# The penalty rows of the second attention: built by GpSimd in four operations, no longer by VectorE in two

## The chip, the cores and the metric

One core of a Trainium2 chip runs the whole kernel, two transformer blocks on a batch of 8 sequences of 512 tokens and 128 features. The metric is the device time in microseconds. Five engines work side by side, each on its own list of instructions in order: TensorE (PE, matrix products into PSUM), VectorE (DVE), ScalarE (ACT), GpSimd (POOL) and SyncE (SP, which issues DMAs). They meet only at semaphores: an instruction raises one when it is done, and `wait_ge` stops an engine's whole list until a count is reached.

## The reference, cut to what matters

The kernel computes x + attention + feed-forward twice, each on the layer norm of x. The change lies in the second attention, whose scores have a penalty added, the same for all 16 heads:

```python
g = sigmoid(hidden @ Wg + bg)                       # one gate per token
Z_I = g;  Z_J = swapaxes(g, 1, 2)                   # of the query (row), of the key (column)
res = (1 - Z_I) * maximum(1 - Z_I - Z_J, 0) + Z_I * minimum(1 - Z_I + Z_J, 1)
scope = clip((s - 2) ** (1 - g) + 2 - abs(i - j), 1e-32, 1)
log_pen = log(maximum(res * scope, 1e-32))
probs = softmax(q @ k.T / sqrt(HEAD_DIM) + log_pen[:, None])
```

s is 512. For each sequence the penalty is a 512x512 matrix; it is computed as four blocks n of 128 query rows, 32 blocks in all.

## The kernel before, in words

**Stages.** Layer norm and projections of the first block, its attention (to about 390 us), its output and expert sum (to about 465), norm and projections of the second block, the second attention (some 540 to 1070 us), then the shared and routed experts.

**The second attention** runs over 32 iterations G = 4b + g, sequence b (0 to 7) and group g of four heads (0 to 3). An iteration has 8 pairs p (0 to 7). For each pair TensorE computes the scores for the row maxima two iterations ahead (`score_max`, L1463), the scores proper with the logarithm of the penalty added by further matrix products (`score`, L1499 and L1511), and for every second pair the weighted values (`weigh`, L1545). VectorE takes the row maxima (`maxima`, L1107), ScalarE the exponentials (L836). The scores and the maxima share three pairs of PSUM banks in turn (`RING`): the scores of pair p need the maximum of pair p - 1 taken, the products of the next maximum need an exponential done. One further bank, `misc` (`m0`), is used for one small job after the other: `fill`, `turn_context`, `turn_maxima`, `turn_penalty`. The order of everything on every engine is written out by hand, by the constants at the top of the file (`GENERIC`, `NORM`, `ROWS_AT`, `ROWS_OUT`).

**One block n of the penalty** goes through these hands. ScalarE writes three 128x512 f32 tiles, `penalty_part` "u", "t" and "s": `pw[0]` (L729), `pw[1]` (L732), `pw[2]` (L736), each with a count on `pens_ok`. VectorE's `penalty_rows(n)` makes of them min(pw[2], 1) * (pw[0] + z - pw[1]) in two operations, L1072 and L1076, writes `pw[3]` and raises `penq_ok`. TensorE transposes `pw[3]` into the `misc` bank (`turn_penalty`, L1390, `pent_ps`). VectorE writes the bank to `penalty` with a lower bound (`penalty_out`, L1084), ScalarE takes the logarithm (L744) and its half-precision part `lp_hi` (L751), GpSimd the remainder `lp_lo` (`penalty_log_lo`, L599), and SP copies both halves to where TensorE reads them (`fold_logs`) at the end of a sequence.

**When.** Blocks 0 to 4 are made before iteration 0, block n = G + 5 in iteration G (0 to 26): its rows behind the maximum of pair 2 on VectorE, its transposes behind pair 5 on TensorE (`GENERIC`, L50), its way out at pair 6 on VectorE. ScalarE computes "u" of the next block, n + 1, at pair 5, and waits there for `penq_ok` of block n, then "t" and "s" at pairs 6 and 7; the logarithm of block n at pair 7 and `lp_hi` at pair 0 of the next iteration.

**GpSimd's list in the second attention**, per iteration G: `penalty_log_lo(G + 4)` (L599, waits for `lp_hi`); `add_context(G - 1)` (L592, waits for VectorE's `normalise`, pair 4); `rows_lo(b)` where g is 1 (L530); `next_stream(b + 1)` where g is 3 and b is below 7 (L541, L518, L524); `send_rows` in iterations 5 to 10 and from 12 on where g is 0 or 1 (two copies, L558 and L559, and four scatters, L562); `split_expert` in iterations 6, 9, 12, 15, 18, 21, 24 and 27 (L571, L573, L575). In that order, and each to its end before the next.

The definitions of these on GpSimd and VectorE and their callers are printed below.

Of the kernel before, what the change touches and what calls it, by code (L numbers as in the profile page):

```python
# [7 lines left out]
ALU = mybir.AluOpType  # L8
# [9 lines left out]
NT = B * S // P  # L18
KB = S // P
# [31 lines left out]
ROWS_AT, ROWS_OUT = 2, 6  # L51
# [20 lines left out]
class Chain:  # L72
# [5 lines left out]
    def link(self, ins):  # L78
        self.k += 1
        ins.then_inc(self.sem, 1)  # L80
        self.eng.wait_ge(self.sem, self.k)
# [28 lines left out]
def scatter_at(G):  # L110

    if 5 <= G <= 10:
        return (G - 5) // 2, (G - 5) % 2
    if G >= 12 and G % 4 < 2:
        return G // 4, G % 4
    return None
# [24 lines left out]
def program(nc, io, out):  # L141
    ctx = ExitStack()
    with ctx:
        def sb(name, shape, dt=F32):
            return ctx.enter_context(nc.sbuf_tensor(name, shape, dt))

        def sem(name):
            return ctx.enter_context(nc.semaphore(name))
# [40 lines left out]
        pw = sb("pw", [P, 4, S])  # L189
# [48 lines left out]
        zc = big[:, 7936:8160].rearrange("p (i t) -> p i t", i=7)  # L238
# [21 lines left out]
        pool_chain = sem("chain_gpsimd")  # L260
# [211 lines left out]
        def _(pool):  # L472
            chain = Chain(pool, pool_chain)
            link = chain.link
            gp = nc.gpsimd
# [26 lines left out]
            a = A[0]  # L502
# [23 lines left out]
            def rows_lo(b):  # L526
                cols = slice(b * S, (b + 1) * S)
                pool.wait_ge(xnT_ok[1], b + 1)
                pool.wait_ge(x_hi_ok, b + 1)
                gp.tensor_tensor(xsplit[:, 1, cols], xnT[:, cols], xsplit[:, 0, cols], ALU.subtract  # L530
                                 ).then_inc(x_lo_ok, 1)
# [13 lines left out]
            def next_stream(b):  # L545
                rows_out(b)
                for t in range(KB):
                    residual(KB * b + t)
                value_bias(b)

            def send_rows(b, c):
                if b == 0 and c == 0:
                    pool.wait_ge(routed, 1)
                if c == 1:
                    pool.wait_ge(d_scat[b % 2], 128 * (b // 2) + 64)
                tiles_of = slice(KB * b, KB * b + KB)
                chain.k += 1
                gp.tensor_copy(stage[:, b % 2, :, D], gate[:, c, tiles_of]).then_inc(pool_chain, 1)  # L558
                link(gp.tensor_copy(stage[:, b % 2, :, D + 1].bitcast(I32), dest[:, c, tiles_of]))  # L559
                for t in range(KB):  # L560
                    n = KB * b + t
                    gp.indirect_dma_start(rows.ap(), bass.IndirectOffsetOnAxis(ap=sidx[:, c, n:n + 1], axis=0),  # L562
                                          stage[:, b % 2, t, :], None).then_inc(d_scat[b % 2], 16)

            def split_expert(e):
                pool.wait_ge(d_raw, 32 * (e + 1))
                if e > 0:
                    pool.wait_ge(d_split, 16 * e)
                else:
                    pool.wait_ge(routed, 1)  # L570
                link(gp.tensor_scalar(w_raw[:, :, :], w_raw[:, :, :], W_SCALE, None, ALU.mult))  # L571
                whole = w_rows[:, 0:2 * F].rearrange("p (n f) -> p n f", f=P)
                gp.tensor_copy(w_out[:, :, 0, :], whole).then_inc(split_ok, 1)  # L573
                pool.wait_ge(split_ok, 2 * e + 1)
                gp.tensor_tensor(w_out[:, :, 1, :], whole, w_out[:, :, 0, :], ALU.subtract).then_inc(split_ok, 1)  # L575
# [9 lines left out]
            a = A[1]  # L585

            def add_context(G):
                b, g = divmod(G, NG)
                pool.wait_ge(a["norm_ok"], G + 1)
                pool.wait_ge(xup_ok, (KB + 1) * (b + 1))  # L590
                dst = x[:, KB * b:KB * b + KB, g * HG * HD:(g + 1) * HG * HD]
                gp.tensor_tensor(dst, dst, ctx_t[:, G % 2].rearrange("p q j d -> p q (j d)"), ALU.add).then_inc(xadd_ok, 1)  # L592

            def penalty_log_lo(n):
                at = slice(n % KB * P, (n % KB + 1) * P)
                pool.wait_ge(a["lphi_ok"], n + 1)
                if n >= KB:
                    pool.wait_ge(a["folded"], 64 * (n // KB))
                gp.tensor_tensor(lp_lo[:, :, at], lnf[:, :, at], lp_hi[:, :, at], ALU.subtract).then_inc(a["lplo_ok"], 1)  # L599

            for n in range(KB):
                penalty_log_lo(n)
            for G in range(GT):
                b, g = divmod(G, NG)
                if b + 1 < B:
                    penalty_log_lo(KB * (b + 1) + g)
                if G > 0:
                    add_context(G - 1)
                if g == 1:
                    rows_lo(b)  # L610
                if b + 1 < B and g == NG - 1:
                    next_stream(b + 1)
                if scatter_at(G) is not None:
                    send_rows(*scatter_at(G))
                if G in SPLIT_AT:
                    split_expert(SPLIT_AT.index(G))
# [293 lines left out]
        def _(dve):  # L910
            chain = Chain(dve, chained)
            link = chain.link
# [138 lines left out]
            def attention_vector(l):  # L1051
                a = A[l]
# [17 lines left out]
                def penalty_rows(n):  # L1070
                    dve.wait_ge(a["pens_ok"], 3 * n + 3)
                    link(vec.scalar_tensor_tensor(pw[:, 0, :], pw[:, 0, :], zc[:, 1, n:n + 1], pw[:, 1, :],  # L1072
                                                  ALU.add, ALU.subtract))
                    if n > 0:
                        dve.wait_ge(a["pent_ps"], n)
                    vec.scalar_tensor_tensor(pw[:, 3, :], pw[:, 2, :], 1.0, pw[:, 0, :], ALU.min, ALU.mult  # L1076
                                             ).then_inc(a["penq_ok"], 1)
# [37 lines left out]
                def normalise(G):  # L1115
                    b, g = divmod(G, NG)
                    dve.wait_ge(a["avt_ps"], G + 1)
                    ps = m0[:, :].rearrange("p (q j c) -> p q j c", q=KB, j=HG)
                    link(vec.reciprocal(rec[:, :, :], ps[:, :, :, HD]))  # L1119
                    ratio = rec[:, :, :].unsqueeze(3).broadcast_to((P, KB, HG, HD))  # L1120
                    if l == 0:
                        cols = slice(g * HG * HD, (g + 1) * HG * HD)
                        dst = context[:, KB * b:KB * b + KB, cols].rearrange("p q (j d) -> p q j d", j=HG)
                    else:
                        if G >= 2:
                            dve.wait_ge(xadd_ok, G - 1)
                        dst = ctx_t[:, G % 2]
                    vec.tensor_tensor(dst, ps[:, :, :, 0:HD], ratio, ALU.mult).then_inc(a["norm_ok"], 1)  # L1128
# [27 lines left out]
                def after_maxima(b, g, p):  # L1156
                    G = NG * b + g
                    if p == NORM[l] and G > 0:
                        normalise(G - 1)
                    n = KB * (b + 1) + g + 1  # L1160
                    if l == 1 and p == ROWS_AT and n < NT:
                        penalty_rows(n)
                    if l == 1 and p == ROWS_OUT and n < NT:
                        penalty_out(n)
                    at = divmod(NI[l] * G + p - 1, NI[l])
                    if G > 0 and p == 0 or p - 1 in GENERIC[l]:
                        what = generic(l, *divmod(at[0], NG), GENERIC[l].get(at[1], ""))
                        if what is None:
                            pass
                        elif what[0] in ("q", "k"):  # L1170
                            part_lo(what[1], "qk".index(what[0]), m0[:, :])
                        elif what[0] == "counts":
                            gates(0, "shares")
                    what = ({(GT - NG, 1): "best", (GT - NG, 4): "second", (GT - NG + 1, 1): "mask"} if l == 0 else
                            {(0, 1): "shifted", (0, 5): "softmax", (1, 1): "best", (1, 5): "second", (2, 1): "scan",
                             (3, 7): "ranks", (4, 1): "slots", (4, 3): "choice0", (4, 5): "choice1", (4, 7): "owners"}
                            ).get((G, p))
                    if what:
                        gates(l, what)
# [605 lines left out]
```

## Time and profile before

| | us |
|---|---|
| median of 3 runs | 1282.46 |
| lowest, highest | 1281.97, 1285.47 |
| the profiled execution | 1277.41 |
| its span, first to last instruction | 1275.7 |

The page of the profile gives busy times by engine: a share of the span is an average over stages with different limits. `L1072 DVE ...` is line 1072 of the kernel on VectorE; `pw<-pw,big` is what it writes and what it reads; in brackets behind a row of a timeline stands how long the engine had been idle before, and what released it. PEclk is TensorE's granted clock as a share of full speed: 1.00 is 2.4 GHz and 0.50 is 1.2 GHz.

### The profile page before, as it was taken

What the parts mean: (1) busy time and instruction counts of PE and PEld (TensorE: products, weight loads), DVE (VectorE), ACT (ScalarE), POOL (GpSimd) and SP (SyncE); (2) the same over time, 40 slices, a digit from 0 to 9 for tenths busy, and PEclk for the clock granted to TensorE, in tenths of its full rate; (3) what the DMA queues carried; (4) which work ended last, traced back from release to release, by engine and by line L of the source; (5) the groups of instructions that cost most, each with busy time, mean ns of one, the idle gap of its engine ahead of it and who ended that gap; (6) DMA issues with size and microseconds to landing.
All of it is one profiled execution on the core that took longest, in us unless ns stands there. A gap on an engine that the chain in (4) does not pass through costs nothing.

```text
span 1275.7 us, 23130 instructions
## 1 busy us (share of the span) xinstructions
PE 1085.3 (85%) x8386; PEld 458.5 (36%) x8386; DVE 908.6 (71%) x1414; ACT 769.0 (60%) x1134; POOL 421.3 (33%) x627
## 2 busy tenths in 40 slices
PE   3678888888878976487989999999998999999995
PEld 1423333323323434222222222222322223677764
DVE  4467767777663884687788888888888752677777
ACT  1136656666553113465767777878877667677764
POOL 2013323333321002101226456355446340144453
PEclk9569989999988996558989999999999999999999
DMA  6931051110100003010212223132223113022216
GB/s 157 206 52 59 10 52 60 59 60 27 34 2 1 0 1 115 1 34 1 59 57 77 78 82 100 43 100 76 76 67 109 35 51 141 22 68 68 69 55 198
DMA packets 95420, 81.68 MB, mean 64 GB/s; under 512 B 21072, under 2 KB 87888, under 8 KB 95312
## 3 DMA queue, kind: packets, MB, share of 16 engines
q1 hardware_dynamic: 76304, 70.12, 20.1%
q0 software_dynamic: 4352, 8.99, 2.1%
q10 hardware_dynamic: 14656, 1.11, 1.2%
q8 instruction: 70, 1.15, 0.4%
q14 instruction: 38, 0.31, 0.1%
HBM read 37.84 MB, written 33.69 MB: 56 GB/s over the span
## 4 chain that ended last, share of the span: by engine, by line
PE 65%; DVE 25%; issue 4%; ACT 3%; ACTq 1%; DMA 1%; POOL 0%; DVEq 0%; POOLq 0%
PE av L1545 14%; DVE mx L1107 14%; PE ring L1511 8%; PE ring L1463 6%; PE ring L1499 5%; PE ring L1635 4%; PE ring L1702 4%; PE misc L1407 3%; PE ring L1711 3%; PE ring L1723 2%; PE misc L1364 2%; PE av L1350 2%; PE misc L1390 2%; DVE parts L1058 2%; DVE pw L1072 2%
## 5 line engine op out<-in xcount | busy, mean ns | idle before, releaser
L1107 DVE TENSOR_REDUCE mx<-ring 128x2 f32<-128x1024 f32 (+2 forms) x448 | 503.5, 1145 | 149.9 <-PE ring L1463 147.6
L836 ACT ACTIVATE probs<-ring 128x1024 f32<-128x1024 f32 (+1 forms) x448 | 427.7, 963 | 248.0 <-PE ring L1511 134.1
L1545 PE MATMUL av<-probs,wx 128*32 128x512 f32 (+3 forms) x2048 | 242.8, 559 | 3.0 <-ACT av_s L706 1.9
L1499 PE MATMUL ring<-qst,kst 32*128 32x512 f16 (+3 forms) x1024 | 173.4, 358 | 76.6 <-DVE mx L1107 71.7
L512 POOL TENSOR_SCALAR_AFFINE_SELECT probs<-probs 128x256 f32<-128x256 f32 x256 | 101.7, 410 | 283.6 <-ACT probs L836 280.3
L1463 PE MATMUL ring<-kst,qst 32*128 32x128 f16 (+3 forms) x1408 | 171.1, 312 | 3.8 <-DVE mx L1107 3.5
L1511 PE MATMUL ring<-lp,fold 128*64 128x512 f16 x1024 | 167.7, 409 | 0.0
L1463 PEld LDWEIGHTS ring<-kst,qst 32*128 32x128 f16 x1408 | 52.1, 94 | 211.6 <-issue 160.9
L621 POOL DMA_INDIRECT routed_y<-pw,probs x72 | 69.8, 970 | 99.8 <-DVE pw L1299 97.7
L599 POOL TENSOR_TENSOR big<-big,lp_hi 128x512 f16<-128x512 f32 x32 | 40.0, 1250 | 161.3 <-ACT lp_hi L751 161.3
L1499 PEld LDWEIGHTS ring<-qst,kst 32*128 32x128 f16 x1024 | 43.5, 92 | 132.9 <-DVE mx L1107 114.6
L1119 DVE RECIPROCAL rec<-misc 128x16 f32<-128x16 f32 x64 | 16.1, 252 | 89.5 <-PE misc L1407 89.5
L1545 PEld LDWEIGHTS av<-probs,wx 128*32 128x32 f32 x2048 | 44.6, 110 | 91.9 <-issue 68.6
L562 POOL DMA_INDIRECT slot_rows<-w_rows,stats x64 | 63.2, 988 | 19.1 <-issue 14.6
L592 POOL TENSOR_TENSOR x<-x,big 128x128 f32<-128x128 f32 x32 | 14.5, 454 | 163.4 <-DVE big L1128 163.4
L884 ACT ACTIVATE pw<-ring 128x512 f32<-128x512 f32 x72 | 43.0, 598 | 31.0 <-PE ring L1702 31.0
L1702 PE MATMUL ring<-wx,pw 128*128 x216 | 58.4, 379 | 2.0 <-DVE pw L1284 2.0
L1723 PE MATMUL ring<-wx,probs 128*128 x288 | 59.3, 273 | 0.8 <-DVE probs L1289 0.8
L1244 DVE SCALAR_TENSOR_TENSOR lp<-ring,nb,lp 128x512 f32<-128x512 f32 x64 | 48.0, 751 | 16.5 <-PE ring L1635 10.9
L1511 PEld LDWEIGHTS ring<-lp,fold 128*64 128x64 f16 x1024 | 36.9, 110 | 62.4 <-issue 62.4
L541 POOL TENSOR_SCALAR w_rows<-x,lnw 128x128 f32<-128x128 f32 x32 | 25.2, 797 | 102.4 <-DVE probs L947 102.4
L1635 PE MATMUL ring<-wx,big 128*128 128x512 f32 (+1 forms) x128 | 58.6, 601 | 0.0
(213 smaller groups left out, 1584.6 us busy)
## 6 DMA issues: line engine op xcount, KB each, us to landing
qk_parts<-parts SPq DMA_DIRECT2D x48, 256.0 KB, 2.7
qst<-qk_parts SPq DMA_DIRECT2D x64, 128.0 KB, 2.5
kst<-qk_parts SPq DMA_DIRECT2D x64, 128.0 KB, 2.6
probs<-slot_rows SPq DMA_DIRECT2D x36, 130.0 KB
slot_rows<-w_rows SPq DMA_DIRECT2D x1, 4644.0 KB, 29.2
lp<-lp_hi SPq DMA_DIRECT2D x16, 256.0 KB, 3.7
lp<-big SPq DMA_DIRECT2D x16, 256.0 KB, 4.4
weight_halves<-big SPq DMA_DIRECT2D x8, 512.0 KB
```

The source lines that it names most:

```text
L512: last = gp.affine_select(out=t, in_=t, compare_op=ALU.is_ge, fill=0.0, base=0, pattern=[[0, 2], [1, P]], channel_multiplier=-1)
L562: gp.indirect_dma_start(rows.ap(), bass.IndirectOffsetOnAxis(ap=sidx[:, c, n:n + 1], axis=0), stage[:, b % 2, t, :], None).then_inc(d_scat ...
L621: gp.indirect_dma_start(routed_y.ap(), bass.IndirectOffsetOnAxis(ap=slot_x[:, k % (2 * SLOT_PAIRS), D + 1:D + 2].bitcast(I32), axis=0), sl ...
L836: nc.scalar.activation(dst, src, ACT.Exp, scale=1.0 / (QK_SCALE * QK_SCALE)).then_inc(a["exp_ok"], 1)
L1107: vec.tensor_reduce(dst, src, AX.X, ALU.max).then_inc(a["m_ok"], 1)
L1463: return mm(pair[:, h, to], qst[rows[h], i, q], kst[rows[h], i, k], **flags)
L1499: return mm(pair[:, h, to], kst[rows[h], i, k], qst[rows[h], i, q], **flags)
L1511: mm(pair[64 * half:64 * half + 64, h, :], fold[:, :], lp[:, b % 2, half, kb, :], start=False, stop=True).then_inc(a["s_ps"], 1)
L1545: mm(av[32 * j:32 * j + 32, q:q + width], vexp[:, b % 2, kb, HG * g + j, :], t[:, h, at:at + width], start=quad == 0, stop=quad == NI[l] / ...
L1635: mm(banks[e % 4], ewT[:, e, :], xnT[:, bass.ds(b * S, S)], start=True, stop=True).then_inc(ff_ps, 1)
L1702: last = mm(banks[k % 2], slot_xT[:, k % 4, hx, :], w_blocks[:, bass.ds(first_of[k], FC), hw, :], start=(i == 0), stop=(i == 2))
L1723: last = mm(to[:, 0:2 * D], tile_split[:, k % 3, 0, c * P:(c + 1) * P], both, start=(c == 0), stop=(c == FC - 1))
```

## The change

GpSimd gets its own `penalty_rows(n)`, called behind `penalty_log_lo` in every iteration G from 0 to 26, for block n = G + 5. VectorE no longer calls its own there; the first five blocks, before iteration 0, are still made by VectorE. GpSimd has four operations where VectorE had two: the lower tile's minimum with 1 and the subtraction, then, behind a wait for both, the addition of the column z, and behind a wait for that the product. `pool_chain` is the semaphore with which GpSimd waits for its own operations (`link` raises it and waits at once; `chain.k` is its count).

```diff
             def penalty_log_lo(n):
...
+            def penalty_rows(n):
+                pool.wait_ge(a["pens_ok"], 3 * n + 3)
+                chain.k += 2
+                gp.tensor_scalar(pw[:, 2, :], pw[:, 2, :], 1.0, None, ALU.min).then_inc(pool_chain, 1)
+                gp.tensor_tensor(pw[:, 0, :], pw[:, 0, :], pw[:, 1, :], ALU.subtract).then_inc(pool_chain, 1)
+                pool.wait_ge(pool_chain, chain.k)
+                link(gp.tensor_scalar(pw[:, 0, :], pw[:, 0, :], zc[:, 1, n:n + 1], None, ALU.add))
+                pool.wait_ge(a["pent_ps"], n)
+                gp.tensor_tensor(pw[:, 3, :], pw[:, 0, :], pw[:, 2, :], ALU.mult).then_inc(a["penq_ok"], 1)
+
             for n in range(KB):
                 penalty_log_lo(n)
             for G in range(GT):
                 b, g = divmod(G, NG)
                 if b + 1 < B:
                     penalty_log_lo(KB * (b + 1) + g)
+                if KB * (b + 1) + g + 1 < NT:
+                    penalty_rows(KB * (b + 1) + g + 1)
                 if G > 0:
                     add_context(G - 1)
...
                     n = KB * (b + 1) + g + 1
-                    if l == 1 and p == ROWS_AT and n < NT:
-                        penalty_rows(n)
                     if l == 1 and p == ROWS_OUT and n < NT:
                         penalty_out(n)
```

## Rows read from the trace of the kernel before

Starts are in us from the start of the span. Each group is one view.

**Rows 1.** Page, part 1: busy us (share of span) xinstructions.
```profile
PE 1085.3 (85%) x8386; PEld 458.5 (36%) x8386; DVE 908.6 (71%) x1414; ACT 769.0 (60%) x1134; POOL 421.3 (33%) x627
```

**Rows 2.** Page, part 4: the chain of waits by engine, share of the span.
```profile
PE 65%; DVE 25%; issue 4%; ACT 3%; ACTq 1%; DMA 1%; POOL 0%; DVEq 0%; POOLq 0%
```

**Rows 3.** Windows, 840 to 900 us: each engine's busy us, granted clock, DMA.
```profile
840.00:900.00 60.00, 58.92 (x442) 17.74 (x442) 48.87 (x55) 49.58 (x64) 28.03 (x33) 0.97 0.31 91
```

**Rows 4.** Timeline, PE: turn_penalty of iterations 5 and 26; start, us, instruction.
```profile
663.92 0.66 PE L1390 MATMUL misc<-ident,pw 128*128 128x128 f32 x4
...
997.79 0.66 PE L1390 MATMUL misc<-ident,pw 128*128 128x128 f32 x4
```

**Rows 5.** Timeline, all engines, an undisturbed stretch (iterations 18, 19): start, us, instruction.
```profile
866.32 1.15 POOL L599 TENSOR_TENSOR big<-big,lp_hi 128x512 f16<-128x512 f32 x1 [1.88 <-ACT lp_hi L751]
...
868.36 0.69 DVE L1076 SCALAR_TENSOR_TENSOR pw<-pw 128x512 f32<-128x512 f32 x1
...
868.46 0.39 PE L1463 MATMUL ring<-kst,qst 32*128 32x512 f16 x2
...
868.97 1.22 DVE L1107 TENSOR_REDUCE mx<-ring 128x2 f32<-128x1024 f32 x1
...
872.99 0.66 PE L1390 MATMUL misc<-ident,pw 128*128 128x128 f32 x4
...
881.08 1.16 POOL L599 TENSOR_TENSOR big<-big,lp_hi 128x512 f16<-128x512 f32 x1 [2.33 <-ACT lp_hi L751]
...
887.66 0.66 PE L1390 MATMUL misc<-ident,pw 128*128 128x128 f32 x4
```

**Rows 6.** Timeline, all engines, iteration 10, with idle time and releaser in brackets.
```profile
740.35 2.51 DVE L1076 SCALAR_TENSOR_TENSOR pw<-pw 128x512 f32<-128x512 f32 x1
...
742.26 1.60 POOL L599 TENSOR_TENSOR big<-big,lp_hi 128x512 f16<-128x512 f32 x1
...
744.04 0.39 PE L1499 MATMUL ring<-qst,kst 32*128 32x512 f16 x2 [2.31 <-DVE mx L1107]
```

**Rows 7.** Windows, 742 to 748 us (columns as in rows 3).
```profile
742.00:744.00 2.00, 0.00 (x0) 0.00 (x0) 2.00 (x3) 0.00 (x0) 1.87 (x2) 1.00 0.45 174
...
746.00:748.00 2.00, 2.00 (x12) 0.30 (x8) 0.77 (x1) 0.08 (x1) 1.46 (x4) 0.50 0.25 72
```

**Rows 8.** Groups by line and shape, DVE: xcount | busy us, mean ns | idle before.
```profile
L1076 DVE SCALAR_TENSOR_TENSOR pw<-pw 128x512 f32<-128x512 f32 x32 | 32.6, 1018 | 1.1
...
L1072 DVE SCALAR_TENSOR_TENSOR pw<-pw,big 128x512 f32<-128x512 f32 x32 | 32.3, 1010 | 1.1 <-ACT pw L736 1.1
```

**Rows 9.** Timeline, PE, iteration 1.
```profile
581.58 0.61 PE L1499 MATMUL ring<-qst,kst 32*128 32x512 f16 x2 [0.67 <-DVE mx L1107]
```

**Rows 10.** Groups by line and shape, POOL (columns as in rows 8).
```profile
L541 POOL TENSOR_SCALAR w_rows<-x,lnw 128x128 f32<-128x128 f32 x32 | 25.2, 797 | 102.4 <-DVE probs L947 102.4
...
L571 POOL TENSOR_SCALAR w_rows<-w_rows 128x1024 f32<-128x1024 f32 x8 | 22.4, 2801 | 0.1
...
L592 POOL TENSOR_TENSOR x<-x,big 128x128 f32<-128x128 f32 x32 | 14.5, 454 | 163.4 <-DVE big L1128 163.4
...
L518 POOL TENSOR_SCALAR x<-x,lnw 128x128 f32<-128x128 f32 x32 | 14.0, 452 | 0.8
...
L524 POOL TENSOR_TENSOR x<-x,bvr 128x512 f32<-128x512 f32 x8 | 10.2, 1273 | 0.7
...
L573 POOL CAST big<-w_rows 128x1024 f16<-128x1024 f32 x8 | 8.3, 1038 | 0.5
```

**Rows 11.** Timeline, POOL, iterations 6 and 7.
```profile
678.26 0.19 POOL L558 COPY w_rows<-stats 128x4 f32<-128x4 f32 x1
...
689.81 1.60 POOL L599 TENSOR_TENSOR big<-big,lp_hi 128x512 f16<-128x512 f32 x1
...
695.23 3.15 POOL L541 TENSOR_SCALAR w_rows<-x,lnw 128x128 f32<-128x128 f32 x4
...
707.05 1.17 POOL L599 TENSOR_TENSOR big<-big,lp_hi 128x512 f16<-128x512 f32 x1
```

## The prediction, made before the result was known

> **What bounds the kernel now.** I read the page's busy times first: PE 85%, DVE 71%, POOL 33% of the span [rows 1]. The kernel as a whole is TensorE's, and GpSimd looks idle. The chain of waits says where that is not the whole truth: PE holds 65% of it and DVE 25% [rows 2], so VectorE ends waits here and there. The windows then locate the stage the change touches. In 840 to 900 us, in the middle of the second attention, PE is busy 58.9 of 60 us at a granted clock of 0.97, DVE 48.9 and POOL 28.0 [rows 3]. So there is almost no room to win on TensorE in an undisturbed stretch, and work is moved from an engine that is 81% busy to one that is 47% busy.
>
> I count time in this stage by the start of `turn_penalty`, the transposes of L1390, because TensorE waits there for the rows (`penq_ok`). Iteration G (0 to 31) turns block n = G+5. Iterations 5 and 26 turn at 663.92 and 997.79 us, 21 steps in 333.87 us [rows 4]. An undisturbed step, 872.99 to 887.66, is 14.7 us [rows 5]. 21 of those would be 308.7, so 25 us go into something else. It is seven long steps, those that end in iterations 7, 8, 10, 13, 16, 22 and 25, some 3.6 us too long each; iteration 10 is the sample [rows 6]. The seven are those behind an iteration in which GpSimd had two or three long jobs and is still at work when VectorE comes to the rows.
>
> What happens there: L1076 takes 2.51 us where it takes 0.69 in an undisturbed iteration, it runs beside GpSimd's `split_expert` and L599, and L599 takes 1.60 for 1.16 [rows 5, 6]. TensorE then stands 2.31 us for the maxima behind it (744.04), and from 746 to 748 the granted clock is 0.50, the lower of its two levels (1.2 GHz), against 1.00 before; that makes up the rest of the 3.6 us [rows 6, 7]. The Trainium skill, page "SBUF — State Buffer", section "SBUF: two separate sides", says that a DVE instruction with two SBUF inputs and a GpSimd one that reads SBUF exclude each other for the whole instruction. By that rule the removal of L1072 and L1076 ends all seven collisions; the trace agrees with 2.51 against 0.69 us.
>
> **What goes.** 27 times L1072 and L1076 leave VectorE (n = 5 to 31); the first five blocks stay. All 32 take 32.6 + 32.3 us, 2.03 a block [rows 8]; 27 of 32 are 55 us, so VectorE's busy time falls to about 854.
> In an undisturbed iteration this is worth almost nothing: L1076 ends at 869.05, while the scores of the next maximum end at 868.46 + 0.39 = 868.85 and that maximum starts at 868.97 [rows 5]. At most 0.1 us of 1.43 is exposed; TensorE's own stream covers the rest.
> In the collisions the whole 25 us goes, if nothing else is late there.
> In iterations 0 to 4 the gating operations crowd VectorE. In iteration 1 TensorE waits 0.67 us for the maximum right behind the rows [rows 9]; in the others the longer waits are ahead of the rows and not theirs. I take 2 us for the five, between 0 and 5 x 1.43 = 7.
>
> **What comes.** 108 instructions on GpSimd, four a block. Two are subtraction and multiplication of two 128x512 f32 tiles: L524 is such a one, 1.27 us each [rows 10]. Two are tensor_scalar on 128x512. The trace has no such shape. By L571 (1024 columns, one constant, 2.80 us) it is 1.40. By L518 (128 columns, two pointer scalars, 0.45 us, the same as the two-input L592 of 128 columns, whose kind grows to L524's 1.27 for 512) it is about 1.3. By L541 (128 columns, subtract and multiply, 0.80 us) it is 2.6, with the same 0.18 us fixed as between L592 and L524, and by the cast L573 (1024 columns, 1.04) it is 0.52 [rows 10]. I take 1.43, just above both, because L571 is nearest in form (in place, f32, one operation). So r = 2 x 1.27 + 2 x 1.43 + two waits in the chain and the signal to TensorE, some 0.1 each = 5.6 us, between 3.8 and 8.0. POOL's busy time rises by 27 x 5.4 = 146 us, to about 567.
>
> Where it stands is what matters. GpSimd's program for iteration G is: L599, which waits for ScalarE's `lp_hi` of pair 0; the four new operations; add_context; then rows_lo, next_stream, send_rows, split_expert where they are due. TensorE's turn waits for the fourth operation, at pair 5, and with it everything in TensorE's order behind it, and ScalarE's next "u" (L729) with its exponentials. In iteration 18 L599 starts at 866.32 and the turn at 872.99: 6.67 us are there. L599 (1.1, pipelined) and r make 6.7. So an undisturbed iteration just fits or is 0.1 late: from a turn to the next L599 it is 881.08 - 872.99 = 8.1, and 8.1 + 6.7 = 14.8 a step in place of 14.7 [rows 5].
>
> Heavy iterations don't fit. Behind the rows GpSimd does add_context (0.4), and then its load; if that is over before 8.1 us have passed, nothing comes of it. The load is 11.6 us in iteration 6 (678.26 to 689.81: send_rows and split_expert) and 11.8 in iteration 7 (695.23 to 707.05: next_stream and send_rows) [rows 11]. Taken apart: next_stream 4 x 0.80 + 4 x 0.45 + 1.27 = 6.2 [rows 10]; so send_rows is 11.8 - 6.2, some 5.5, and split_expert 11.6 - 5.5 = 6.1; rows_lo is a subtraction of L599's shape, some 1.1 net of overlap. That gives 11.6 for iterations 12 and 24, 12.3 for 15, and 12.7 for 9 and 21, where all three of rows_lo, send_rows and split_expert are due. The next turn comes 0.4 + load + 6.7 after this one: 18.7, 18.9, 19.8, 18.7, 19.4, 19.8, 18.7 = 134.0 us for seven steps. TensorE stands 4 to 5 us in one piece in each. In iteration 10 a stand of 2.31 us was followed by a stretch at the low clock [rows 6, 7], and of the 3.6 us some 1.3 are left for it; I add 1.5 us to each step behind a heavy one that is not itself heavy, six of them: 8.1 + 1.5 + 6.7 = 16.3, together 97.8. The other eight: 8 x 14.8 = 118.4. Sum 350.2 against 333.9 [rows 4]: **+16.3**. With -2 of the early iterations: **+14 us**. In iterations 0 to 4 the steps are longer on VectorE's account and GpSimd has no scatter and no split yet, so it is in time there; behind iteration 26 no rows are left. SP's queue holds expert_out behind `split_ok`, but split_expert ends 13 us after a turn at the latest, as today, and SP's next shift is due later.
>
> In short, the collision of two engines is exchanged for a queue on one of them, and that queue is in front of TensorE. The profiled execution took 1277.4 us (span 1275.7), so I expect about 1291.5 for such a one; the median of the runs is 1282.46, 5 us more, and on it I put the 14: **1296.5 us**.
>
> **The rivals.**
> (a) Cheap one-input operations. If tensor_scalar runs at the cast's rate [rows 10], r is 3.8. The seven heavy steps lose 1.8 each, 12.6, the fourteen others 0.1 each: 16.3 - 14 - 2 = 0, so 1282.5. Against it: L571 and L518 are both tensor_scalar and both slow. The Trainium skill, "GPSIMD Engine Reference", section 4.1, calls one-input operations on GpSimd roughly line-rate, and its section 3.1 has 769 ns for 512 elements; by an estimate from that page r would be 4.3 and the change +4 us, which speaks for this rival; L571's 2.80 us for 1024 columns speaks against it.
> (b) Faster. VectorE's relief counts and the queue doesn't: r at 3.8, and TensorE, standing only 2 to 3 us, keeps its high clock. Place: the six steps behind heavy ones, 1.5 us each: 0 - 9 = -9, so 1273.5. It decides from r = 3.8 downwards together with a clock of 1.00 behind each stand; rows 7 speak against the clock.
> (c) Slow tensor_scalar, like L541: r = 8.0, and since all 21 steps hang on GpSimd, 2.4 us more each: 16.3 + 50 - 2 = +64, so 1347. Between this and the forecast every 0.1 us on r is 2.1 us on the time.
> (d) The same queue, the clock kept: the six steps cost 14.8: +5, 1287.5.
>
> **Chances.** Forecast (r 5.2 to 6.2, clock falls) 0.55; (a) 0.10; (b) 0.08; (c), anything beyond r = 6.2, 0.15; (d) 0.12. The range, 1282 to 1319, takes in (a) and (d) and r up to 6.6 or so. What a measurement can tell from no change is about 0.3%, 3.8 us. (b) is faster, 0.08; of (a) most and a little of (d) is within, 0.10; the rest is slower, 0.82. The likeliest case alone: 1288 to 1309.
>
> **What would show it.** Right: in the waits PE L1390 <- POOL pw as a large new row, some 30 us; each of the seven heavy turns preceded by 4 to 5 us of idle PE and followed by a clock of 0.5; L599 at 1.15 throughout; GpSimd's four operations at 1.4, 1.27, 1.4, 1.27; undisturbed steps at 14.7 to 14.9; L1072 down to 5 executions. Wrong: tensor_scalar under 1 us (then a or b), or over 1.8 (then c); undisturbed steps below 14.5, which would say that VectorE bounded them; another new wait as large as that on L1390, for instance ScalarE's L729 delaying exponentials beyond TensorE's own stand.

## The result, and the profile after

| | median us | runs | from to |
|---|---|---|---|
| before, shown with the result | 1283.95 | 4 | 1281.97 to 1285.47 |
| after | 1311.88 | 4 | 1305.43 to 1319.06 |
| before, beside the repeat | 1287.08 | 23 | 1280.66 to 1294.88 |
| after, repeated | 1312.78 | 6 | 1304.73 to 1320.15 |

The change makes the kernel slower: the ratio is 1.0197, with an interval of 1.0156 to 1.0237, and 1.0206 (1.0163 to 1.0249) in the repeat, 26 to 28 us by the medians. I had forecast slower, 1296.5 us, a range of 1282 to 1319, and +14 us on the kernel before. The direction and the place were right and the time lies in the range. The size was half of what came.

The page after, its busy times and its chain of waits by engine; they answer [rows 1, 2]:

```profile
PE 1086.5 (83%) x8386; PEld 459.1 (35%) x8386; DVE 864.8 (66%) x1360; ACT 769.5 (59%) x1134; POOL 566.8 (43%) x735
...
PE 50%; DVE 19%; POOL 17%; issue 5%; ACT 5%; DMA 2%; ACTq 1%; SPq 0%; POOLq 0%; DVEq 0%
```

GpSimd was in no link of the chain that one could see (0%), now it is in 17% of it, at 43% busy. The window of 60 us in the same stage (columns as in rows 3) answers [rows 3]: PE 52.9 for 58.9, POOL 49.8 for 28.0 us. This one holds the stand of iteration 16, which ends at 867.59; in the kernel before the stand of that iteration ended at 839.56, ahead of the window.

```profile
860.00:920.00 60.00, 52.88 (x399) 15.81 (x397) 39.51 (x42) 44.04 (x57) 49.82 (x50) 0.94 0.28 80
```

Line numbers have moved: the rows on GpSimd are L604, L605, L607 and L609, the turn is L1400, ScalarE's "u" is L741, the row maxima are L1119, VectorE's rows L1084 and L1088. The turns of iterations 5 and 26, which answer [rows 4], from the timeline of PE:

```profile
676.18 0.63 PE L1400 MATMUL misc<-ident,pw 128*128 128x128 f32 x4 [0.31 <-POOL pw L609]
...
1030.66 0.63 PE L1400 MATMUL misc<-ident,pw 128*128 128x128 f32 x4
```

21 steps in 354.5 us, for 333.9. The undisturbed iteration, from the timeline of all engines, answers [rows 5]:

```profile
899.37 0.63 PE L1400 MATMUL misc<-ident,pw 128*128 128x128 f32 x4 [0.34 <-POOL pw L609]
...
907.16 1.15 POOL L599 TENSOR_TENSOR big<-big,lp_hi 128x512 f16<-128x512 f32 x1 [1.46 <-ACT lp_hi L763]
...
908.29 1.49 POOL L604 TENSOR_SCALAR pw<-pw 128x512 f32<-128x512 f32 x1
...
909.75 1.27 POOL L605 TENSOR_TENSOR pw<-pw 128x512 f32<-128x512 f32 x1
...
911.13 1.57 POOL L607 TENSOR_SCALAR pw<-pw,big 128x512 f32<-128x512 f32 x1
...
912.79 1.27 POOL L609 TENSOR_TENSOR pw<-pw 128x512 f32<-128x512 f32 x1
...
914.20 0.63 PE L1400 MATMUL misc<-ident,pw 128*128 128x128 f32 x4 [0.42 <-POOL pw L609]
```

L599 and the four run without a gap, and TensorE's turn starts 0.14 us behind the last of them, having stood 0.42 us. From 907.16 to 914.20 it is 7.04 us (I had 6.7), and from the turn of iteration 18 to 907.16 it is 7.79 (I had 8.1); the step is 14.83 where it was 14.7. Iteration 10, the sample of [rows 6], from the same view, with the turn of iteration 11 behind it:

```profile
758.16 1.16 POOL L599 TENSOR_TENSOR big<-big,lp_hi 128x512 f16<-128x512 f32 x1
...
763.77 1.26 POOL L609 TENSOR_TENSOR pw<-pw 128x512 f32<-128x512 f32 x1
...
765.13 0.81 ACT L741 ACTIVATE pw<-big 128x512 f32<-128x512 f32 x1 [4.37 <-POOL pw L609]
765.18 1.09 PE L1400 MATMUL misc<-ident,pw 128*128 128x128 f32 x4 [5.51 <-POOL pw L609]
...
775.21 1.15 POOL L599 TENSOR_TENSOR big<-big,lp_hi 128x512 f16<-128x512 f32 x1 [4.35 <-ACT lp_hi L763]
...
782.24 0.63 PE L1400 MATMUL misc<-ident,pw 128*128 128x128 f32 x4 [0.42 <-POOL pw L609]
```

L599 has no idle time ahead of it: GpSimd comes straight from the split of iteration 9. It takes 1.16 us, where it took 1.60 beside VectorE's rows [rows 6]: that collision is gone. In its place TensorE stands for 5.51 us, and ScalarE with it. The windows behind the turn answer [rows 7]; the granted clock is at its lower level again, 1.2 GHz. In windows of one us it is 0.50 from 764 to 770, five us of them with TensorE at work; in the kernel before it was 0.50 from 746 to 748, with 0.60 and 0.69 on either side:

```profile
765.00:767.00 2.00, 1.82 (x10) 1.01 (x12) 0.13 (x1) 0.81 (x1) 1.72 (x5) 0.50 0.00 0
767.00:769.00 2.00, 2.00 (x12) 0.20 (x8) 1.69 (x2) 1.12 (x2) 1.39 (x3) 0.50 0.16 56
```

In the view of waits (engine, line, waited for: us in total, times, longest us) these are two new rows:

```profile
PE misc L1400 <- POOL pw L609: 37.2, 22, 5.5
...
ACT pw L741 <- POOL pw L609: 23.6, 7, 4.4
```

And the groups by line and shape, first VectorE's, which answer [rows 8], then GpSimd's, to be held against [rows 10]:

```profile
L1088 DVE SCALAR_TENSOR_TENSOR pw<-pw 128x512 f32<-128x512 f32 x5 | 6.0, 1191 | 0.2
L1084 DVE SCALAR_TENSOR_TENSOR pw<-pw,big 128x512 f32<-128x512 f32 x5 | 3.7, 744 | 1.1 <-ACT pw L748 1.1
```

```profile
L607 POOL TENSOR_SCALAR pw<-pw,big 128x512 f32<-128x512 f32 x27 | 42.4, 1570 | 2.8
L604 POOL TENSOR_SCALAR pw<-pw 128x512 f32<-128x512 f32 x27 | 40.8, 1513 | 0.0
L599 POOL TENSOR_TENSOR big<-big,lp_hi 128x512 f16<-128x512 f32 x32 | 37.3, 1166 | 140.8 <-ACT lp_hi L763 140.8
L609 POOL TENSOR_TENSOR pw<-pw 128x512 f32<-128x512 f32 x27 | 34.3, 1272 | 2.2
L605 POOL TENSOR_TENSOR pw<-pw 128x512 f32<-128x512 f32 x27 | 34.3, 1270 | 0.0
```

The two operations with two inputs take the 1.27 us of L524. The two tensor_scalar take 1.51 and 1.57, against the 1.43 that I took. L599 is back at 1.17 on the mean from 1.25.

**Where the difference of the two profiled executions lies.** I cut both at the first turn of all (block 0, two iterations ahead of iteration 0) and at the turns of iterations 5 and 26.

| us | before | after | difference |
|---|---|---|---|
| start to the first turn | 524.3 | 535.4 | +11.0 |
| first turn to iteration 5 | 139.6 | 140.8 | +1.2 |
| iterations 5 to 26, 21 steps | 333.9 | 354.5 | +20.6 |
| from there to the end | 277.9 | 277.7 | -0.2 |
| span | 1275.7 | 1308.4 | +32.7 |

The first line needs an explanation, since no instruction differs there. The repeat has it.

### The profile page after: what moved, and what is told of

Its sections match the earlier page's. It is cut to its first block, busy times and chain, and to the rows that moved or that the text cites. A ratio compares the mean times of both kernels' runs of the same rounds, so it can differ in the third digit from the quotient of the medians.

```text
span 1308.4 us, 23184 instructions
## 1 busy us (share of the span) xinstructions
PE 1086.5 (83%) x8386; PEld 459.1 (35%) x8386; DVE 864.8 (66%) x1360; ACT 769.5 (59%) x1134; POOL 566.8 (43%) x735
## 3 DMA queue, kind: packets, MB, share of 16 engines
q8 instruction: 70, 1.15, 0.4%
## 4 chain that ended last, share of the span: by engine, by line
PE 50%; DVE 19%; POOL 17%; issue 5%; ACT 5%; DMA 2%; ACTq 1%; SPq 0%; POOLq 0%; DVEq 0%
PE av L1555 10%; DVE mx L1119 10%; PE ring L1645 4%; PE ring L1521 4%; PE ring L1473 4%; PE ring L1712 3%; PE ring L1509 3%; PE ring L1721 3%; POOL pw L607 3%; POOL pw L604 2%; PE ring L1733 2%; PE misc L1417 2%; POOL pw L605 2%; POOL pw L609 2%; POOL big L599 2%
## 5 line engine op out<-in xcount | busy, mean ns | idle before, releaser
L1119 DVE TENSOR_REDUCE mx<-ring 128x2 f32<-128x1024 f32 (+2 forms) x448 | 504.7, 1146 | 228.7 <-PE ring L1473 225.9
L599 POOL TENSOR_TENSOR big<-big,lp_hi 128x512 f16<-128x512 f32 x32 | 37.3, 1166 | 140.8 <-ACT lp_hi L763 140.8
L1131 DVE RECIPROCAL rec<-misc 128x16 f32<-128x16 f32 x64 | 16.2, 253 | 88.8 <-PE misc L1417 88.8
L1400 PE MATMUL misc<-ident,pw 128*128 128x128 f32 x128 | 25.4, 333 | 55.3 <-POOL pw L609 37.2
```

Of the source, the lines that this page charges most:

```text
L1119: vec.tensor_reduce(dst, src, AX.X, ALU.max).then_inc(a["m_ok"], 1)
```

## The experiments

Each ratio is to runs of the kernel before that were taken beside it. The cuts of each one's trace:

| kernel | ratio to before | interval | first turn | to iteration 5 | 21 steps |
|---|---|---|---|---|---|
| before | | | 524.3 | 139.6 | 333.9 |
| changed | 1.0197 | 1.0156 to 1.0237 | 535.4 | 140.8 | 354.5 |
| changed, again | 1.0206 | 1.0163 to 1.0249 | 526.9 | 143.5 | 354.8 |
| light iterations only | 0.9939 | 0.9914 to 0.9964 | 534.9 | 139.4 | 326.9 |
| heavy iterations only | 1.0127 | 1.0083 to 1.0170 | 533.2 | 139.6 | 345.9 |
| between the jobs | 1.0003 | 0.9974 to 1.0031 | 528.0 | 140.4 | 333.9 |
| from iteration 5 on | 1.0160 | 1.0127 to 1.0192 | 530.6 | 139.4 | 355.4 |
| without the minimum | 1.0025 | 1.0000 to 1.0050 | 526.7 | 142.9 | 332.3 |
| planned order | 0.9898 | 0.9873 to 0.9923 | 529.7 | 139.6 | 321.3 |
| planned, one split later | 0.9979 | 0.9951 to 1.0008 | 531.3 | 139.6 | 329.7 |
| before, again (one execution) | | | 524.5 | 139.6 | 333.8 |

### The changed kernel, again

No edit.

> The changed kernel once more, unaltered, to see what repeats. Profiled once, its span was 32.7 us over that of the kernel before: 20.6 in the 21 steps from the turn of iteration 5 to that of 26 (354.5 against 333.9), 1.2 between the first turn of all and iteration 5, and 11.0 ahead of the first turn, where no instruction differs. Theory A (the extra ahead of the first turn belongs to the one execution, not to the change): the 21 steps take 354 to 356 us again, while the start of the first turn moves freely between 524 and 536 us; time 1300 to 1315. Theory B (the change itself slows the first attention): the first turn again at 534 us or later.

The 21 steps took 354.8 us, the first turn came at 526.9, from the timeline of PE:

```profile
526.87 1.09 PE L1400 MATMUL misc<-ident,pw 128*128 128x128 f32 x4 [3.97 <-DVE pw L1088]
...
670.38 0.63 PE L1400 MATMUL misc<-ident,pw 128*128 128x128 f32 x4 [0.32 <-POOL pw L609]
```

The same kernel, 8.5 us earlier there: theory A. Most of the start of the first turn belongs to the execution. The other changed kernels have it between 526.7 and 534.9; 533.2 and 534.9, in the two kernels that follow, would have fitted theory B as well, the 526.9 here doesn't. What this trace adds in the changed stretches, 21.0 in the steps and 3.9 ahead of them, is 24.9 us, and the medians of this comparison differ by 25.7. The 32.7 us of the first pair of spans were too many: that execution of the kernel before had an early first turn, and the one after a late one.

### Light iterations only, and heavy iterations only

```diff
+BEHIND_HEAVY = (7, 8, 10, 13, 16, 22, 25)
...
-                if KB * (b + 1) + g + 1 < NT:
+                if KB * (b + 1) + g + 1 < NT and on_gpsimd(G):
                     penalty_rows(KB * (b + 1) + g + 1)
...
+                    if l == 1 and p == ROWS_AT and n < NT and not on_gpsimd(G):
+                        penalty_rows(n)
```

`on_gpsimd(G)` is `G >= 5 and G not in BEHIND_HEAVY` in the first, `G in BEHIND_HEAVY` in the second.

> GpSimd builds the rows only in the 15 iterations from 5 on that don't follow an overloaded one; VectorE builds those of iterations 0 to 4 and of 7, 8, 10, 13, 16, 22, 25. Theory A (the loss is GpSimd's lateness behind its own long jobs): the seven collisions of the kernel before stay as they are, the other steps take 14.8 in place of 14.7: the 21 steps 335 to 336 us, time within 3 us of the kernel before. Rival C (every block costs, wherever it is built): 14/21 of the loss stays, 347 us in the steps, time +13 or more. Theory B: the first turn late by 10 us here too.

> The complement: GpSimd builds only the rows of iterations 7, 8, 10, 13, 16, 22 and 25, VectorE all others. Theory A: seven steps of 18.8 to 20.0 us (135 together), six steps behind them 16.5 for the low clock, eight at 14.7: 352 us, so +18 in the steps and about +18 in time, nearly all of the loss of the 21 steps by seven blocks. Rival C: a third of it, +7. The collisions of VectorE with split_expert must be gone (L1084 and L1088 at 0.74 and 0.69).

Heavy only: +12.0 us in the steps, where I expected 18, from seven blocks. The seven long steps are 18.2 to 19.3 us (131.7 together) and not 135, the six behind them 96.7 and not 99. The reason is in the chain of GpSimd's list: where its own rows are not in front of add_context, it starts its long jobs at VectorE's normalise, 0.8 us ahead of the turn (add_context at 686.79, the turn of iteration 6 at 687.55), where the changed kernel starts them 0.2 us ahead (690.77 and 690.96). The next L599 starts 11.2 us behind that turn, not 11.8. Of the changed kernel's loss in the steps, seven blocks alone make over half (12.0 of 21.0), a third of it would have been 7; rival C falls. Theory A's "nearly all" was too much.

Light only: I expected 335 to 336 us and no change. It took 326.9, and the kernel is faster than before by 0.6%. The light steps took 14.8 us as expected. What I had wrong is that the seven collisions stay. Three of them, in iterations 10, 16 and 22, shrank from 18.1 to 18.4 us a step to 15.1 to 15.3. VectorE's L1089 (L1072 of before) starts 2.2 us behind the start of the split, where it started 3.1 us behind it, and L1089 and L1093 (L1076 of before) then come on other operations of it. Timeline of all engines, iteration 10:

```profile
746.56 2.82 POOL L576 TENSOR_SCALAR w_rows<-w_rows 128x1024 f32<-128x1024 f32 x1
...
748.72 0.74 DVE L1089 SCALAR_TENSOR_TENSOR pw<-pw,big 128x512 f32<-128x512 f32 x1
...
749.45 1.04 POOL L578 CAST big<-w_rows 128x1024 f16<-128x1024 f32 x1
749.50 1.53 DVE L1093 SCALAR_TENSOR_TENSOR pw<-pw 128x512 f32<-128x512 f32 x1
```

L1089 runs its 0.74 us beside the end of L576 (L571 of before) without loss, L1093 is held up by the cast for 0.8 us; in the kernel before it met a tensor_tensor and took 2.51 [rows 6]. TensorE's wait for the maximum behind them shrinks from 2.31 to 0.72 us, and the granted clock stays at 1.00. So what such a collision costs hangs on where in the other engine's list it falls, and a shift of 0.9 us was enough to take it from 3.7 us a step to 0.6.

### Between the jobs

```diff
                 if b + 1 < B:
                     penalty_log_lo(KB * (b + 1) + g)
-                if KB * (b + 1) + g + 1 < NT:
-                    penalty_rows(KB * (b + 1) + g + 1)
...
+                early = max(len(jobs) - 1, 1)
+                for job in jobs[:early]:
+                    job()
+                if KB * (b + 1) + g + 2 < NT:
+                    penalty_rows(KB * (b + 1) + g + 2)
+                for job in jobs[early:]:
+                    job()
```

`jobs` are the due ones of rows_lo, next_stream, send_rows and split_expert.

> All 27 blocks on GpSimd, but the rows of the next iteration are built ahead of the last long job of this one (behind the first, where there is one only), in place of behind next iteration's L599. Scalar's three tiles are there 6 us after a turn, the rows end 12 us after it, the next turn is due at 14.7. Theory A: no turn waits for GpSimd, no collision with the split is left, so the 21 steps take 21 x 14.7 = 309 us, 25 less than before and 46 less than the changed kernel; time about 1258. Rival D (GpSimd is simply too full, 27 x 5.8 us cannot be placed anywhere): the heavy steps stay at 18 us or more. Rival E (the collisions only move, to whatever VectorE does then): steps of 15 to 16 us.

The ratio is 1.0003: 25 us less than the changed kernel and no gain on the one before. Twelve of the 21 steps took 14.4 to 14.7 us, as theory A had it, and none of the six collisions with the split is left. In four others (iterations 7, 11, 17 and 19) the turn waited 1.0 to 1.7 us for GpSimd's rows, which theory A had excluded. And the step to iteration 8 took 26.1 us, that to iteration 20 19.9, that to iteration 12 18.4. None of the three theories has this; that GpSimd is simply too full (rival D) is not it either, as the steps to iterations 13, 16, 22 and 25 took 14.7 to 15.0 us. Timeline, iterations 7 and 8:

```profile
698.55 2.78 POOL L571 TENSOR_SCALAR w_rows<-w_rows 128x1024 f32<-128x1024 f32 x1
...
704.60 1.16 POOL L599 TENSOR_TENSOR big<-big,lp_hi 128x512 f16<-128x512 f32 x1
...
707.69 1.30 SPq L393 DMA_DIRECT2D lp<-big  x1
...
713.62 0.18 PEld L1529 LDWEIGHTS ring<-lp,fold 128*64 128x64 f16 x4 [10.43 <-DMA lp<-big]
```

Line numbers have moved again: L571 begins the split, L1529 is TensorE's read of `lp`. L599 had been harmless when late in the kernel before, but it is the last input of the DMAs to `lp` that TensorE reads at the first pair of each sequence. In iteration 7 it is due for that, and I had put the split in front of it. TensorE stood 10.4 us. The stands of 3.1 and 4.1 us ahead of the turns of iterations 12 and 20 are for the same DMA.

### From iteration 5 on

`on_gpsimd(G)` is `G >= 5`, else as in the two above.

> As the changed kernel, but VectorE still builds the rows of iterations 0 to 4, where the gating runs. Theory A2 (in iterations 1, 2 and 4 GpSimd's new operations hold up the gating operations of VectorE that read two SBUF tiles, of the scan at L1021 to L1024 one took 1.43 us for 0.41, and TensorE waits for the maximum behind them): from the first turn to that of iteration 5 139.6 us as in the kernel before, where the changed kernel had 140.8 and 143.5; the 21 steps 354.7 as in the changed kernel; time 1 to 4 us below it. Rival (the early stretch only varies from run to run): 140 to 143 us again.

The early stretch took 139.4 us, against 140.8 and 143.5 in the changed kernel and 142.9 without the minimum, and the steps 355.4. Theory A2 stands: the change costs 1 to 4 us in iterations 0 to 4, where I had forecast a gain of 2. The relief of VectorE is there too: the step to iteration 0 took 15.97 us before, 14.53 and 14.35 in the two traces of the changed kernel. But the step to iteration 2 took 23.86 before, then 26.15 and 27.24. The timeline of all engines shows how. `scan` is a chain of twelve operations on VectorE, L1005 to L1012 in the kernel before:

```profile
597.46 0.54 DVE L1005 TENSOR_TENSOR gt<-gt 128x256 f32<-128x256 f32 x1
598.04 0.17 DVE L1009 COPY big<-gt 128x8 f32<-128x8 f32 x1
...
598.91 0.41 DVE L1010 TENSOR_TENSOR big<-big 128x240 f32<-128x240 f32 x1
...
600.61 0.23 DVE L1009 COPY big<-big 128x128 f32<-128x128 f32 x1
...
602.82 0.61 PE L1499 MATMUL ring<-qst,kst 32*128 32x512 f16 x2 [2.96 <-DVE mx L1107]
```

In the changed kernel GpSimd's four operations run beside it:

```profile
605.24 1.30 DVE L1017 TENSOR_TENSOR gt<-gt 128x256 f32<-128x256 f32 x1
606.23 1.66 POOL L604 TENSOR_SCALAR pw<-pw 128x512 f32<-128x512 f32 x1
606.58 0.46 DVE L1021 COPY big<-gt 128x8 f32<-128x8 f32 x1
607.07 0.42 DVE L1022 TENSOR_TENSOR big<-gt 128x248 f32<-128x248 f32 x1
...
607.86 1.26 POOL L605 TENSOR_TENSOR pw<-pw 128x512 f32<-128x512 f32 x1
607.95 1.43 DVE L1022 TENSOR_TENSOR big<-big 128x240 f32<-128x240 f32 x1
...
610.90 1.48 POOL L609 TENSOR_TENSOR pw<-pw 128x512 f32<-128x512 f32 x1
...
611.29 1.17 DVE L1021 COPY big<-big 128x128 f32<-128x128 f32 x1
...
614.44 0.61 PE L1509 MATMUL ring<-qst,kst 32*128 32x512 f16 x2 [6.80 <-DVE mx L1119]
```

From the start of the first operation to that of the last it was 3.74 us and is 7.58. TensorE, which already stood 2.96 us for the maximum that is queued behind the scan, stands 6.80, so the whole of its longer stand is here. Of the 3.8 us, two operations with two SBUF inputs make 1.8 (1.30 for 0.54 and 1.43 for 0.41). The other 2.1 are in the five copies, which have one input: 3.02 for 0.94 us together.

### Without the minimum

```diff
-                chain.k += 2
-                gp.tensor_scalar(pw[:, 2, :], pw[:, 2, :], 1.0, None, ALU.min).then_inc(pool_chain, 1)
+                chain.k += 1
```

> The changed kernel without the first of the four operations (the minimum of scope with 1 is left out, so the penalty is another), r = 4.3 for 5.8 us. Theory A (the four operations are on TensorE's path wherever GpSimd is late, and just fit elsewhere): the seven long steps 1.5 us shorter, 17.3 to 18.5 (124.7 together for 135.2), the light steps 14.7 for 14.8, the six behind long ones as before for the low clock or shorter: 21 steps 342 to 345 us, time 10 to 12 us below the changed kernel. Rival F (the stands are set by something else, the scatter or the split alone): all steps unchanged.

The penalty is another one here, but the operations left are the same. The steps took 332.3 us, 22.5 less than the repeat of the changed kernel, for one operation of 1.5 us a block; I expected 10 to 12. Rival F falls. The seven long steps lost 2.0 each (121.6 for 135.2), the six behind them 1.3 each (93.6 for 101.2), the light ones 0.15. The 2.0 are 1.5 and 0.5 more, since rows that end ahead of the turn let add_context and the long jobs begin sooner. So the four operations are on TensorE's path in every iteration, if only by 0.15 us in the light ones, and in an overloaded one a microsecond on them costs more than a microsecond.

### Planned order

From iteration 11 on GpSimd does rows and L599 of the next iteration together, as soon as the three tiles of the rows are there, by a table worked out from the durations above; VectorE builds the rows of iterations 0 to 4, 7, 8 and 10.

```diff
+ROWS_BEHIND = {11: 1, 12: 1, 13: 1, 14: 0, 15: 1, 16: 0, 17: 1, 18: 0, 19: 0, 20: 0, 21: 1, 22: 0, 23: 1, 24: 1, 25: 1}
...
+                at = ROWS_BEHIND.get(G, -1)
+                for i in range(len(jobs) + 1):
+                    if i == at:
+                        penalty_rows(G + KB + 2)
+                        penalty_log_lo(G + KB + 1)
+                    if i < len(jobs):
+                        jobs[i]()
```

> The order that the run with the rows between the jobs asks for: there the 10.1 us of TensorE in iteration 8 and 3.1 in iteration 12 were waits for the DMA of lp behind a late L599. Here, from iteration 12 on, rows and L599 of the next iteration go together ahead of the next job of GpSimd as soon as the rows' three tiles are there (6.1 us after a turn), and in iterations 0 to 4, 7, 8 and 10 VectorE builds the rows. Theory A: the steps to iteration 11 as in the run with only the light iterations on GpSimd, 95.8 us, then 15 steps of 14.7 and one stand of 1.5: 318 us, 16 less than the kernel before, time about 1.2% below it. Rival G (GpSimd is full whatever the order): steps of 16 us or more at iterations 13, 16, 22, 25. Rival H (the low clock was there without any stand): granted clock below 1.00 between iterations 12 and 21.

The ratio is 0.9898 (0.9873 to 0.9923), a median of 1268.93 us: faster than both kernels. The steps took 321.3 us, 3 more than worked out: steps to iterations 12 to 22 took 14.4 to 15.3 us, and the step to iteration 12, 18.4 us in the run with the rows between the jobs, has 14.4 and no wait for `lp`. This bears out that wait as the cause there. Rival G falls (14.7 to 15.0 us in the steps to iterations 13, 16, 22 and 25), and so does rival H: the granted clock is 1.00 from iteration 12 to 22. Iterations 23 and 24 took 16.2 and 18.4, a turn that waited 1.5 and again 3.1 for the DMA of `lp`, behind a split at the end of a full iteration 21.

### Planned order, one split later

```diff
+SPLIT_ON_GPSIMD = (6, 9, 12, 15, 18, 22, 24, 27)
```

in place of `SPLIT_AT` in GpSimd's list alone, and rows first in iterations 23 and 24.

> The planned order with its one weak place mended: there 16.2 and 18.4 us went into the steps to iterations 23 and 24, 1.5 of them a turn that waited for rows and 3.1 a wait for the DMA of lp, both behind a split_expert that came on top of a full iteration 21. Here GpSimd does that split in iteration 22, where nothing else is due, and in iterations 23 and 24 the rows and L599 go first. Theory A: both waits go, one of 1.5 us comes in iteration 26: 21 steps 317 to 318 us for 321.3, time 3 to 4 us below the planned kernel, 1.2% below the kernel before. Rival G (GpSimd is full, the wait only moves): the steps 321 us again, with a wait for lp or for the rows between iterations 24 and 26. A third way: SyncE's queue, which waits for the split's end before it sends the weights on, holds back the shift row behind it, and TensorE stands for qst.

The third way it was: the step to iteration 24 took 25.5 us, and the kernel lost most of its gain (0.9979). The waits of iterations 23 to 25:

```profile
PE ring L1529 <- DMA qst<-mrow: 4.9, 1, 4.9
...
PE ring L1541 <- DMA lp<-big: 3.9, 1, 3.9
```

ScalarE had the shift row ready at 937.4, SyncE sent it at 949.4: its queue had waited for the end of the split, at 947.7, to send the weights on. The turn of iteration 26 waited 2.8 us for its rows, where 1.5 was expected.

### The kernel before, again

> The kernel before, once more, for a second trace. Theory A: the 21 steps 333.9 us and the early stretch 139.6 again, to 0.5; the first turn anywhere from 524 to 536 us, since the first attention differs from one execution to the next. Theory B (the change is what moves the first turn): 524 us.

333.8 and 139.6 us, as expected; the first turn came at 524.5, as theory B has it too. Two traces of this kernel have it early and nine of others have it at 526.7 or later, so that a part of the spread ahead of the first turn has to do with the kernel is not excluded. That the changed kernel has it at 535.4 and at 526.9 shows that most of the 11 us has not.

## Why the prediction was right or wrong, point by point

- **The mechanism** from iteration 5 on: right. GpSimd's rows stand in front of TensorE's turn, the overloaded iterations make it wait, the wait in the view of waits came out at 37.2 us where I had said some 30, the stands at 4.4 to 5.5 where I had said 4 to 5 (in iteration 8 only 2.1), with a clock of 0.5 behind them, L599 back at 1.15 us, and VectorE's rows at five executions.
- **The steps one by one**: right to 0.2 us in the heavy and the light ones (seven heavy 135.2 us for 134.0, eight light 118.4 for 118.4), and in part by luck, as two misses cancel. From L599 to the turn it is 7.0 us in each of the 21 steps and not 6.7, which is 7 us in all. From the turn to the next L599 it is 7.8 us in the light ones and not 8.1; I had kept that stretch as it was before, and why it became shorter is not shown. In the heavy ones it is 86.0 us together and not 87.1.
- **r**: 5.9 us against 5.6, mostly by the 1.51 and 1.57 us of the two tensor_scalar, for which I had taken 1.43. This is the 0.3 us between L599 and the turn.
- **The low clock behind a stand**: mis-sized. The stretch from the turn to the next L599 is 9.8 us on the mean behind the heavy ones, 2.0 more than in the light ones, where I had added 1.5, taken from a stand of 2.31; the six steps took 100.8 for 97.8. The clock stays low for longer behind the longer stand (from 764 to 770 in iteration 10), but that all of the 2.0 us is the clock was not tested. Steps altogether: +20.6 and +21.0 for +16.3.
- **Iterations 0 to 4**: the step that failed. I forecast -2 us, and it came out at +1.2 and +3.9. The gain is there: the steps that became shorter, among those to iterations 0 to 5, lost 1.8 to 2.0 us. What I had put at nothing is what GpSimd's new operations do to VectorE there, 3.2 us in one trace and 5.7 in the other. I had written that GpSimd is in time in these iterations, and so it is, but it runs beside the gating operations and holds them up. That the removal of L1072 and L1076 ends the seven collisions was right; that nothing takes their place was not. The section "SBUF: two separate sides" of the page "SBUF — State Buffer" of the Trainium skill states the exclusion with a GpSimd instruction that reads SBUF for every VectorE instruction with two SBUF inputs, and I had applied it only to the two that leave. L1022 at 1.43 for 0.41 us beside the subtraction L605 agrees; more than half of the loss in iteration 2 is in copies with one input.
- **The sum**: +14 forecast; +22 and +25 by the two changed stretches of the two traces, +28 and +26 by the medians beside them. Of the 10.6 us that the second trace has more than the forecast, 4.7 are in the steps and 5.9 in the early iterations.
- **The base**: the profiled execution of before (1277.4) was at the low end of its runs. Setting the change on the median was right. That the time lies within 1282 to 1319 is owed to the width of the range, whose upper end stood for an r of 6.6 and not for a loss in iterations 0 to 4; it lies above the 1288 to 1309 of the likeliest case alone.
- **The rivals**: (a) and (b) needed a cheap tensor_scalar; it is dearer than the forecast's. "Cheap" in the sense of r = 4.3 was run in effect, without the minimum: the 21 steps then take 332.3, 1.5 under before, where my formula had them some 6 us above: the six steps behind long ones gained 1.3 each, which I had not given them. (c) began at an r of 6.2, where 5.9 came, and its 64 us needed 8.0. In (d) the clock would have held; it did not.

## What to carry to other kernels

An engine that is 47% busy can still be full where it counts: lay its list over the iterations one by one, and see which ones leave a gap of the size of the new work ahead of the instruction that will wait for it. When an operation moves to GpSimd, go through everything that VectorE does from SBUF to SBUF beside its new place, copies too, not only through what leaves VectorE. And an instruction that was harmless when late (here L599, or SyncE's weights) may be the one that a critical DMA is queued behind once the order is turned round.

## What the runs showed of the hardware that I had not expected

- GpSimd's tensor_scalar on 128x512 f32 with one operation takes 1.51 us with a constant and 1.57 with a pointer scalar, more than its tensor_tensor of two such tiles, 1.27.
- Beside a GpSimd tensor_scalar a VectorE operation with two SBUF inputs took its normal time (L1022 0.42 and 0.39 us beside L604 and L607 in iteration 2 of the changed kernel, L1089 0.74 beside L576), but a copy didn't (L1021 0.40 to 0.55 us for 0.17 to 0.19). Beside a GpSimd tensor_tensor both waited (L1022 1.43 for 0.41, L1021 1.17 for 0.23, L1076 2.51 for 0.69), and beside a cast L1093 did (1.53 for 0.69). The section "SBUF: two separate sides" of the page "SBUF — State Buffer" of the Trainium skill has a VectorE instruction with two SBUF inputs and any GpSimd one that reads SBUF as exclusive; for the tensor_scalar these traces say otherwise, and the measurement decides.
- The work ahead of the first turn, unchanged, took up to 11 us more or less in eleven executions of nine kernels (first turn at 524.3 to 535.4). A single span is no measure of a change of that size; cutting the trace at the same instruction is.
